# Out-projection, residual and layer norm inside the attention's block, in four-layer network inference on one core

### What is the reference?

```python
q_big = einsum('bshk,hkq->bshq', (hidden_q @ Wq.T).reshape(b, s, H, K), w_kc_q)
q_r = einsum('bshq,hqr->bhsr', q_big, W_qr)            # q_big with rope in layers 1 and 3
k_r = einsum('bld,hdr->bhlr', kv_rope, W_kr)
attn = softmax(einsum('bhsr,bhlr->bhsl', q_r, k_r))
ctx_lat = einsum('bhsd,hkd->bshk', einsum('bhsl,bld->bhsd', attn, kv_rope), w_kc_kv)
return ctx_lat.reshape(b, s, H * K) @ Wo.T
...
x = x + L0_xattn(layernorm(x), ctx_512, ...)
x = x + L0_ffn(layernorm(x), ...)                      # and so on for layers 1, 2, 3
```

### What does the change do?

The work of `add_attention` for layers 0, 1 and 3 moves into the block of `attend`. TensorE projects token tiles 0 and 1 right after the last batch's values, then does the last batch's totals, then tiles 2 to 6, with the transposes of tile t-2 ahead of tile t. The projections use the three banks of `ps_max` and the transposes three banks of `ps_s`, where before there were four banks each. VectorE does the residual and norm of tiles 0 and 1 ahead of the last batch's inversion and product. The small loads of the next stage's router or ternary weights are issued at the end of the attention's list of loads, into buffers that a layer now owns. Layer 2 keeps `add_attention`.

```diff
-def attend(net, tag, rotation=None, first_batch=None):
+def attend(net, tag, split, following, rotation=None, first_batch=None):
...
+        def last_batch(t):
+            return ((t + 1) * P - 1) // S
...
         def _(sp):
...
+            following(sp)
...
         def _(pe):
+            def output(t):
+                pe.wait_ge(out_done, last_batch(t) + 1)
+                if t >= NO:
+                    pe.wait_ge(x_done, t - NO + 1)
+                for j in range(HP):
+                    last = nc.tensor.matmul(ps_max[:, t % NO, 0:D], net.cT[:, j, t * P:(t + 1) * P], net.m[:, j, :],
+                                            start=(j == 0), stop=(j == HP - 1))
+                last.then_inc(o_mm, 1)
+
+            def turn_rows(t):
+                pe.wait_ge(norm_done, t + 1)
+                if t >= NO:
+                    pe.wait_ge(taken, t - NO + 1)
+                for k in range(KT):
+                    last = nc.tensor.transpose(turned(t)[:, k, :], normed(t)[:, k * P:(k + 1) * P], net.ident[:])
+                last.then_inc(turns_done, 1)
...
                 values(b, 8)
                 maxima(b + 2, 1)
+            output(0)
+            output(1)
             totals(B - 1)
+            for t in range(2, TT):
+                turn_rows(t - 2)
+                output(t)
+            turn_rows(TT - 2)
+            turn_rows(TT - 1)
...
         def _(act):
...
+            root(0)
             take_totals(B - 1)
+            root(1)
+            for t in range(2, TT):
+                copy(t - 2)
+                root(t)
+            copy(TT - 2)
+            copy(TT - 1)
...
         def _(dve):
+            def close(t):
+                # residual, bn_stats, bn_aggr, reciprocal, normalise: the operations of add_attention
...
+            if rotation:
+                for i in range(rotation.NB):
+                    dve.wait_ge(rotation.low_out[i], 16 * len(range(i, B, rotation.NB)))
+            close(0)
+            close(1)
             invert(B - 1)
             divide(B - 1)
+            for t in range(2, TT):
+                close(t)
+                low(t - 2)
+            low(TT - 2)
+            low(TT - 1)
```

More of the change, by code:

```diff
@@ L711, in attend @@
         neg_max = [sb(f"neg_max{i}", [P, TT], F32R) for i in (0, 1)]
-        total = [sb(f"total{i}", [KP, NQ]) for i in (0, 1)]
+        total_rows = [sb(f"total{i}", [P, NQ]) for i in (0, 1)]
+        total = [t[0:KP, :] for t in total_rows]
         raw = [sb(f"raw{i}", [P, CH]) for i in (0, 1)]
@@ L736, in attend @@
         out_done = sem("out_done")
+        stats, mv = sb("stats", [P, TT, 6]), sb("mv", [P, TT, 2])
+        std, rstd = sb("std", [P, TT]), sb("rstd", [P, TT])
+        o_mm, x_done, stats_done, mv_done = sem("o_mm"), sem("x_done"), sem("stats_done"), sem("mv_done")
+        std_done, rstd_done, norm_done = sem("std_done"), sem("rstd_done"), sem("norm_done")
+        turns_done, high_done, taken = sem("turns_done"), sem("high_done"), sem("taken")
         block = ctx.enter_context(nc.Block())
@@ L752, in halves, with tile, turned, normed @@
             return 2 * (TL * b + t) + c + 1
+        NO = 3
+        TURNED = (0, 1, 3)
+        def tile(h, t):
+            return h[:, :, t * P:(t + 1) * P]
+        def turned(t):
+            return ps_s[:, TURNED[t % NO], 0:D].rearrange("p (k c) -> p k c", k=KT)
+        def normed(t):
+            return total_rows[0][:, t % NO * D:(t % NO + 1) * D]
+        def last_batch(t):
+            return ((t + 1) * P - 1) // S
         @block.sync
@@ L922, in _, with root, copy @@
                 maxima(b + 2, 1)
+            output(0)
+            output(1)
             totals(B - 1)
+            for t in range(2, TT):
[3 more added lines that the diff above has]
+            turn_rows(TT - 1)
         @block.scalar
         def _(act):
+            def root(t):
+                act.wait_ge(mv_done, t + 1)
+                nc.scalar.activation(std[:, t:t + 1], mv[:, t, 1:2], ACT.Sqrt, bias=net.eps[:, 0:1]).then_inc(std_done, 1)
+            def copy(t):
+                act.wait_ge(turns_done, t + 1)
+                if t == 0:
+                    act.wait_ge(dve_added, KD * B)
+                last = nc.scalar.activation(tile(net.hT, t), turned(t), ACT.Copy)
+                if split:
+                    nc.scalar.activation(tile(net.h_high, t), turned(t), ACT.Copy).then_inc(high_done, 1)
+                else:
+                    last.then_inc(taken, 1)
             def row(b):
@@ L978, in _, with low @@
                 nc.scalar.activation(raw[b % 2][:], ps_v[:, 0:CH], ACT.Copy).then_inc(raw_done, 1)
+            root(0)
             take_totals(B - 1)
+            root(1)
[4 more added lines that the diff above has]
+            copy(TT - 1)
         @block.vector
         def _(dve):
+            def close(t):
+                dve.wait_ge(o_mm, t + 1)
+                nc.vector.tensor_tensor(net.x[:, t, :], ps_max[:, t % NO, 0:D], net.x[:, t, :], ALU.add).then_inc(x_done, 1)
+                dve.wait_ge(x_done, t + 1)
+                nc.vector.bn_stats(stats[:, t, :], net.x[:, t, :]).then_inc(stats_done, 1)
+                dve.wait_ge(stats_done, t + 1)
+                nc.vector.bn_aggr(mv[:, t, :], stats[:, t, :]).then_inc(mv_done, 1)
+                dve.wait_ge(std_done, t + 1)
+                nc.vector.reciprocal(rstd[:, t:t + 1], std[:, t:t + 1]).then_inc(rstd_done, 1)
+                dve.wait_ge(rstd_done, t + 1)
+                if t >= NO:
+                    dve.wait_ge(turns_done, t - NO + 1)
+                nc.vector.tensor_scalar(normed(t), net.x[:, t, :], mv[:, t, 0:1], rstd[:, t:t + 1],
+                                        ALU.subtract, ALU.mult).then_inc(norm_done, 1)
+            def low(t):
+                if split:
+                    dve.wait_ge(high_done, t + 1)
+                    nc.vector.tensor_tensor(tile(net.h_low, t), turned(t), tile(net.h_high, t).bitcast(F32),
+                                            ALU.subtract).then_inc(taken, 1)
             def maximum(b, j):
@@ L1158, in _, with __init__, load, route @@
             copy(TT - 1)
-def route(net, tag, n, top_k, w_name, bias_name, turn, early, stored):
+class RouteInputs:
+    def __init__(self, net, ctx, tag, n, w_name, bias_name, turn):
+        self.net, self.n, self.w_name, self.bias_name, self.turn = net, n, w_name, bias_name, turn
+        sb, _, sem = phase_tools(net, ctx, tag + "in")
+        self.w, self.bias, self.ids = sb("w", [P, KT, n]), sb("bias", [P, n]), sb("ids", [P, n])
+        self.w_raw = sb("w_raw", [n, D]) if turn else None
+        self.w_in = sem("w_in")
+    def load(self, sp):
+        w = self.net.inp[self.w_name]
+        if self.turn:
+            sp.dma_start(self.w_raw[:], w).then_inc(self.w_in, 16)
+        else:
+            sp.dma_start(self.w[:], w.rearrange("(k p) e -> p k e", p=P)).then_inc(self.w_in, 16)
+        sp.dma_start(self.bias[:], self.net.inp[self.bias_name].partition_broadcast(P)).then_inc(self.w_in, 16)
+        sp.dma_start(self.ids[:], self.net.inp["expert_ids"][0:self.n].partition_broadcast(P)).then_inc(self.w_in, 16)
+def route(net, tag, n, top_k, inputs, turn, early, stored):
     nc = net.nc
@@ L1169, in route @@
         sb, ps, sem = phase_tools(net, ctx, tag + "r")
-        w, bias, ids = sb("w", [P, KT, n]), sb("bias", [P, n]), sb("ids", [P, n])
-        w_raw = sb("w_raw", [n, D])
+        w, bias, ids, w_raw, w_in = inputs.w, inputs.bias, inputs.ids, inputs.w_raw, inputs.w_in
         rank = sb("rank", [P, TT, n])
@@ L1177, in route @@
         gate_t, one_rows = sb("gate_t", [n, NT]), sb("one_rows", [2, NT])
-        w_in, turned, turn_out = sem("w_in"), sem("turned"), sem("turn_out")
+        turned, turn_out = sem("turned"), sem("turn_out")
         l_mm, gap_done, exp_done, gate_done = sem("l_mm"), sem("gap_done"), sem("exp_done"), sem("gate_done")
@@ L1181, in route @@
         step = sem("step")
[L1183 to L1191, removed]
         ps_l, ps_t, ps_w = ps("ps_l", [P, 512]), ps("ps_t", [P, 2, 512]), ps("ps_w", [P, 512])
@@ L1530, in _, with experts_0 @@
                                                 gate[:, u, c * CH:(c + 1) * CH], ALU.mult).then_inc(hid_done, 1)
-def experts_0(net, after):
+def experts_0(net, inputs, after):
     def load(part, m, u, bufs):
@@ L1552, in router, with __init__, load, ternary_layer @@
     def router(early, stored):
-        route(net, "L0", E0, TOP0, "L0_ffn_router_w", "L0_ffn_router_bias", False, early, stored)
+        route(net, "L0", E0, TOP0, inputs, False, early, stored)
     run_experts(net, "L0", (E0 * F0 // P, 4), load, True, ACT.Silu, router, 32, 4, after=after)
-def ternary_layer(net):
+class TernaryInputs:
+    def __init__(self, net, ctx):
+        self.net = net
+        sb, _, sem = phase_tools(net, ctx, "L1in")
+        self.w, self.bias, self.w_in = sb("w", [P, KT, D]), sb("bias", [P, D]), sem("w_in")
+    def load(self, sp):
```

(63 more changed lines are left out.)

### What did one profiled run look like?

How to read it: one execution, slowest core, us unless ns; L and a number is a source line. 1 busy time by engine, 2 the same in 40 slices (tenths; PEclk the granted TensorE clock), 3 DMA queues, 4 the chain that set the end, 5 groups by cost and what they waited for, 6 DMA issues and landing times. The chain is left out here.

```text
span 2526.8 us, 34893 instructions
## 1 busy us (share of the span) xinstructions
PE 2326.3 (92%) x11959; PEld 1666.0 (66%) x11959; DVE 1537.9 (61%) x1759; ACT 1075.5 (43%) x2118; POOL 1291.7 (51%) x746
## 2 busy tenths in 40 slices
PE   7899999995899989989999987987898999999878
PEld 5666666654799976556666655776664666666568
DVE  3468888855344447756776754553676667767334
ACT  3456555551444422235545441244221545454345
POOL 0077887870233325547777760012343777777313
PEclk9899999997899999979999997898997999999979
DMA  4222222201344431132323201003222223231023
GB/s 125 69 69 57 69 69 61 63 16 28 101 112 117 115 87 48 33 78 60 81 57 84 58 16 25 1 18 106 55 62 50 57 65 76 57 85 45 1 92 106
DMA packets 139330, 162.47 MB, mean 64 GB/s; under 512 B 68566, under 2 KB 111728, under 8 KB 139200
## 3 DMA queue, kind: packets, MB, share of 16 engines
q1 hardware_dynamic: 139200, 160.78, 25.4%
HBM read 130.06 MB, written 19.66 MB: 59 GB/s over the span
## 5 line engine op out<-in xcount | busy, mean ns | idle before, releaser
L988 DVE TENSOR_REDUCE L_neg_max<-L_ps_max 128x1 fp32r<-128x1500 f32 x327 | 561.6, 1717 | 304.4 <-PE L_ps_max L822 302.0
L1063 POOL TENSOR_TENSOR L_total<-L_total,L_prob 125x896 f32<-125x896 f32 x288 | 621.8, 2159 | 40.8 <-POOL L_total L1063 0.4
L946 ACT ACTIVATE L_prob<-L_ps_s 125x448 f32<-125x448 f32 x864 | 400.5, 561 | 315.9 <-PE L_ps_s L856 315.5
L854 PE MATMUL L_ps_s<-L_q,L_k_all 128*125 128x448 f32 x864 | 319.1, 369 | 0.0
L1063 POOL TENSOR_TENSOR L_total<-L_prob 125x896 f32<-125x896 f32 x48 | 109.3, 2277 | 287.0 <-ACT L_prob L946 287.0
L822 PE MATMUL L_ps_max<-L_k_all,L_q 128*128 128x500 f32 x747 | 229.7, 417 | 12.3 <-DVE L_neg_max L988 8.3
L856 PE MATMUL L_ps_s<-net_h_high,L_k_low 65*125 65x448 f32 x624 | 229.2, 367 | 0.0
L1063 POOL TENSOR_TENSOR L_total<-L_total,net_hT 125x896 f32<-125x896 f32 x96 | 209.0, 2177 | 13.7 <-ACT L_prob L946 0.9
L822 PEld LDWEIGHTS L_ps_max<-L_k_all,L_q 128*128 128x128 f32 x747 | 134.9, 194 | 107.1 <-issue 77.0
L856 PE MATMUL L_ps_s<-net_h_high,net_h_low 65*125 65x448 f32 x528 | 197.4, 374 | 0.0
L1529 POOL TENSOR_TENSOR L0f_hid<-L0f_prod,L0f_gate 128x448 f32<-128x448 f32 x72 | 89.4, 1246 | 209.0 <-DVE L0f_prod L1501 209.0
(11 more groups left out here) (440 smaller groups left out, 4719.7 us busy)
## 6 DMA issues: line engine op xcount, KB each, us to landing
L0f_gate<-gates SPq DMA_DIRECT2D x72, 224.0 KB, 3.7
L_k_all<-kv_high SPq DMA_DIRECT2D x40, 375.0 KB, 6.8
net_h_high<-L_q SPq DMA_DIRECT2D x48, 224.0 KB, 2.8
L3f_gate<-gates SPq DMA_DIRECT2D x16, 448.0 KB, 3.8
net_cT<-in_L_xattn_Wq SPq DMA_DIRECT2D x24, 256.0 KB, 2.8
net_cT<-in_L_xattn_Wo SPq DMA_DIRECT2D x48, 128.0 KB, 2.3
rope_raw<-in_ctx SPq DMA_DIRECT2D x16, 375.0 KB
kv_rows<-rope_kv SPq DMA_DIRECT2D x16, 375.0 KB
```

What stands on the lines that cost most here:

```text
L854: nc.tensor.matmul(ps_s[0:KP, (n - 1) % 4, 0:CH], k_all[b % 3][:, t * KP:(t + 1) * KP], net.q[:, b, c * CH:(c + 1) * CH], start=True, stop ...
L946: nc.scalar.activation(prob[(TL * b + t) % NP][:, c * CH:(c + 1) * CH], ps_s[0:KP, (halves(b, t, c) - 1) % 4, 0:CH], ACT.Exp).then_inc(exp ...
L988: nc.vector.tensor_reduce(neg_max[b % 2][:, j:j + 1], three, AX.XY, ALU.max, negate=True).then_inc(max_done, 1)
L1063: nc.gpsimd.tensor_tensor(total[b % 2][:], prob[TL * b % NP] if t == 1 else total[b % 2][:], prob[(TL * b + t) % NP], ALU.add).then_inc(po ...
```

### How long did it take before?

| | |
|---|---|
| time, median of 3 runs | 2532.04 us (2527.24 to 2532.68) |
| profiled execution: own time | 2528.56 us |
| profiled execution: span | 2526.8 us |
| PE (TensorE matmul) busy | 2326.3 us, 92% |
| DVE (VectorE) busy | 1537.9 us, 61% |
| POOL (GpSimd) busy | 1291.7 us, 51% |
| ACT (ScalarE) busy | 1075.5 us, 43% |
| mean granted TensorE clock | 0.94 |

### What did the forecast say?

TensorE's line was taken to bound the changed stretches, with VectorE's tile work fitting under it. Three layers' gains of 11 us and a little, 34 us, came off 2532 us: 2498 us, 2492 to 2506 in 8 cases of 10.

### Did it help?

The kernel now needs 1.2% less time.

After the change the kernel takes 2501.47 us (median of 4 runs, 2500.17 to 2502.58); the kernel before, timed beside it, 2532.36 us (median of 4, 2527.24 to 2535.38). The ratio is 0.988, with a 95% interval of 0.9863 to 0.9897: 30.9 us less. Predicted were 34 us less, 2498 us, in a range of 2492 to 2506.

What follows compares the result with a forecast made beforehand.

Steps and rivals of the forecast that it cites:

- The wait of TensorE at the end of each latent attention: Layer 3, behind the last values: TensorE works 1.8 of 11.5 us; after the change it goes on without a pause.
- Thirty-one us for the new stretch, 11 us less in layer 3: Layer 3, values' end to last row: tiles 25.7, totals 1.1, norm, transposes and copies 4 us; 31 instead of 42.3.
- Layer 0 perhaps 1 us richer: End of layer 0's attention: gains perhaps 1 us more than the others, since its restart was slower.
- The slow restart: Layer 3, behind the pause: clock 0.69, then 0.82 over 8.7 us; goes away when TensorE continues without a pause.
- The way to the other side: Seven tiles in three layers: clock falls anyway in unbroken fp32 work, 75 us lost against 34, 2573 us; slower: 0.02.
- The sum is 34 us: 2532 - 34 = 2498: Whole kernel: 3 x 11 us and a little from layers 0, 1 and 3, taken off the time before.

### Why was the prediction right, and where it was off?

**The wait of TensorE at the end of each latent attention is the cause: right.** The prediction said that TensorE stands nearly still for 11.5 us there (layer 3), because the last batch's sums, inversion and product must be done before any token tile is projected, and that tiles 0 to 5 don't need them. After the change TensorE is busy in 11.50 of the 11.50 us behind the values, where it was busy in 1.81, and the stretch from the last values matmul to the next stage's first matmul shrinks from 44.3, 42.8 and 43.1 us in layers 0, 1 and 3 to 31.7, 31.6 and 31.6 us. The 35.2 us divide as follows, by runs that built the change up in steps. With one block in place of two but every tile behind the last batch, the stretches lose 2.3 us and the kernel took 2533.3 us against 2531.4 us: neither the block that is gone nor the earlier loads are the cause. With the tiles free to start once the totals are in, ahead of the inversion and the product, another 14.7 us go, and the kernel took 2522.3 us. With tiles 0 and 1 ahead of the totals, the change as made, the last 18.1 us go, and it took 2501.5 us. That last step is three waits of 4.0 us for the sums and 6.1 us of slower clock behind them: the first two tiles 7.84, 9.34 and 8.84 us instead of 7.17, and the totals of two layers 1.76 us instead of 0.97.

**Thirty-one us for the new stretch, 11 us less in layer 3: right.** Seven tiles at 3.67 us, 1.1 us of totals and 4 us of norm and copies behind them were expected up to the last row; it took 30.3 us (2350.03 to 2380.32), 12.0 us less than before. With the change of block behind it the gain is 11.5 us. The totals do wait behind tile 1, for 3.1 us where 2.5 were forecast. The last batch is divided 12.9 us behind the values against 10.3 before, and tile 6 starts 10 us after that, so this delay costs nothing, as forecast. Not foreseen was that the fused block ends dearer: from the last row to the next stage's first matmul it is 1.33 us where it was 0.78.

**Layer 0 perhaps 1 us richer: right,** 12.6 against 11.2 and 11.5 us; its restart had been the slowest.

**The slow restart is part of the gain: right.** The kernel before with discarded matmuls in the waits, which moves no useful work, has stretches 3.0, 1.6 and 1.6 us shorter, because the first tiles run at full clock. So at least 6.2 of the 35.2 us are clock and not waiting. The Trainium skill, TensorE: Matmul & The Clock Gate, section "HAM oscillation — how this bites in real kernels", says that a pause of TensorE is paid a second time, since the matmuls behind it run at the lower clock. This case's traces agree: the granted clock in layer 3 was 0.82 over the first two tiles before and 1.00 after.

**The way to the other side, a clock that falls during unbroken projection work and costs 75 us: did not come.** The clock was 1.00 through all seven tiles in all three layers, both after the change and in the kernel with discarded matmuls in its waits.

**"The sum is 34 us: 2532 - 34 = 2498": the mechanism right, the term for the rest of the kernel mis-sized.** The prediction took the gain of the three stretches over into the time in full, with nothing for unchanged code. The stretches gave 35.2 us, 1 us more than forecast; the spans of the two profiled executions differ by 26.6 us and the medians by 30.9 us. So 4.3 us were lost by the medians and 8.6 us in this pair of traces. That 2501.5 us lies inside the range of 2492 to 2506 owes nothing to a term for this loss; the range was wide enough for it.

The traces show 6.1 of the 8.6 us in layer 2's weight preparation, which took 28.1 us at clock 0.50 where it had taken 21.9 us at 0.66. With layer 1's end put back as it was, the preparation took 22.0 us again, and the kernel 2507.6 us, 6.1 us above the changed one where layer 1's stretch alone would make 11.2. What sets the clock in that preparation stays open. It took 22 us in two kernels, both with layer 1's end as it was. It took 28 us in five: the one with the change, two that wait for the sums in one block, the kernel before with discarded matmuls in its waits, and the one with the ternary layer delayed by 1.0 us. It took 25 us in the one delayed by 2.6 us. So neither a pause in layer 1's end nor the fused block explains it alone.

Two explanations are left, and no run decides between them: that the clock there hangs on where in time TensorE's bursts and pauses fall, which each edit shifts, and that it differs between executions whatever the kernel. The record speaks for a good share of the second. The kernel delayed by 1.0 us took 2494.55 us in its fastest execution, at a mean clock of 0.945, and 2509.00 us in its slowest, at 0.938; the kernel before took 2526.2 us at 0.940 and 2546.06 us at 0.932. Layer 0's attention, ahead of which none of the edited code runs, starts at 107.5 us in the kernel before and at 111.0 us in the one with discarded matmuls, with the clock at 0.91 and 0.86 over the 84 and 88 us that lead up to it; in the changed kernel and its variants it starts at 106.2 to 111.8 us. The Trainium skill, TensorE: Matmul & The Clock Gate, section "What's actually happening", says that the moment at which the clock changes isn't tied to the kernel's start and varies from run to run. The differing starts and clocks above agree with that; each kernel here has one profile, so no trace shows the preparation of one kernel twice. The other 2.5 us of this pair lie scattered (layer 0's part ahead of the stretch is 1.3 us longer) and are within what the kernel before shows between its own executions.

### What carries over to other kernels?

Where one engine waits at the end of a stage for the last piece of a result, ask which parts of the next stage don't need that piece, and put those into the wait; the gain is the wait plus the slow clock behind it. Fusing two blocks is only the means: by itself it brought 2.3 us of 35. And a local gain of 35 us carried over as 31 here: beside the sum for the changed stretches, allow a few us for the clock in unchanged stretches. Before a few us in unchanged code are put down to an edit, look at how far executions of one kernel lie apart, here up to 20 us, and at a stretch that runs ahead of the edit.

### What did the runs show of the hardware?

- TensorE can be busy without a gap for 28.0 us and stay at its lower clock all the while: in layer 2's weight preparation, made of transposes and matmuls on 16 partitions, the granted clock was 0.50 throughout (five kernels of eight), 0.57 (one) or 0.66 (two).
- The same 32 matmuls of 16x64 took 4.0 us or 7.1 us, by the clock; the 16 transposes ahead of them took 3.6 us in every trace shown above, with the matmuls beside them at either speed.
- With the last batch's sums put ahead of tiles 0 and 1 in the changed kernel, a pause of 3.8 us in layer 3 was spent at clock 1.00, and the clock was 0.73 over the 6.3 us of work behind it. In layers 0 and 1 the same pause of 4.0 us had 0.96 and 0.91, and the totals behind it 0.50. Most of the price of a pause stands behind it, in rows that show TensorE busy.
- Keeping TensorE busy with discarded matmuls saved 6.2 us in the stretches where that was done, though they held the block open for 0.7 us in layer 3, and nothing that can be measured in the kernel's time: other stretches of that trace, layer 2's preparation among them, ran at a lower clock.
- Executions of one kernel differ in mean granted clock, and in time with it: 0.945 to 0.938 and 2494.55 to 2509.00 us in the changed kernel with its ternary layer delayed by 1.0 us, 0.940 to 0.932 and 2526.2 to 2546.06 us in the kernel before.
